# Four adjacent W2 rows to a partition, with W1 and b1 columns taken at a stride of four

### Which function is being tuned?

```python
def _L0_ffn_ref(hidden_states, Wr, W1, b1, W2, b2):   # E, D, F = 8, 128, 512
    x = hidden_states.reshape(b * s, d)
    router_probs = jax.nn.softmax(x @ Wr, axis=-1)
    expert_idx = jnp.argmax(router_probs, axis=-1)
    p_max = jnp.max(router_probs, axis=-1, keepdims=True)
    def expert_mlp(w1, bb1, w2, bb2):
        h = jax.nn.gelu(x @ w1 + bb1, approximate=False)
        return h @ w2 + bb2
    outs = jax.vmap(expert_mlp)(W1, b1, W2, b2)
    onehot = jax.nn.one_hot(expert_idx, e, dtype=x.dtype)
    return (p_max * jnp.einsum('te,etd->td', onehot, outs)).reshape(b, s, d)

xn = _layernorm(x, axis=-1)
s = _L0_attn_ref(xn, norm_weight, w_qkv, temperature, w_out)   # attention over channels
x = x + s * _silu(_L0_ffn_ref(xn, Wr, W1, b1, W2, b2))
```

### Which lines change?

The hidden units are dealt to the four chunks in another way. Before, chunk c held units 128c to 128c+127; after, it holds units c, c+4, c+8 and so on. So W2 is loaded with rows 4f to 4f+3 of an expert on partition f (2 KB that lie together in device memory, where there were four pieces of 512 bytes), and the stationary operands taken from W1 and b1 in SBUF have a stride of four elements (16 bytes) between columns, where they had a stride of one. The products, their number and shapes, and the slices of `w2s` that they read are the same. The load of W1 into SBUF is unchanged.

```diff
+        w1_by_c = [w[:].rearrange("d (f c) -> d c f", c=FC) for w in w1r]
+        b1_by_c = b1s[:].rearrange("e (f c) -> e c f", c=FC)
...
-            sp.dma_start(w2s[:].rearrange("f (e c d) -> f e c d", e=E, c=FC),
-                         w2.rearrange("e (c f) d -> f e c d", c=FC)).then_inc(w2_in, 16)
+            sp.dma_start(w2s[:].rearrange("f (e r) -> f e r", e=E),
+                         w2.rearrange("e (f c) d -> f e (c d)", c=FC)).then_inc(w2_in, 16)
...
             for c in range(FC):
-                last = t.matmul(b1_ps[:, c, :], b1s[:, c * P:(c + 1) * P], of_e[:], start=True, stop=True)
+                last = t.matmul(b1_ps[:, c, :], b1_by_c[:, c, :], of_e[:], start=True, stop=True)
...
                 for c in range(FC):
-                    last = t.matmul(hT_ps[odd][:, c * P:(c + 1) * P], w1r[k % RING][:, c * P:(c + 1) * P],
+                    last = t.matmul(hT_ps[odd][:, c * P:(c + 1) * P], w1_by_c[k % RING][:, c, :],
                                     xTs[k % XT_RING][:], start=True, stop=True)
```

### What did one profiled run look like?

How to read it: one execution, slowest core, us unless ns; L and a number is a source line. 1 busy time by engine, 2 the same in 40 slices (tenths; PEclk the granted TensorE clock), 3 DMA queues, 4 the chain that set the end, 5 groups by cost and what they waited for, 6 DMA issues and landing times.

```text
span 80.7 us, 2131 instructions
## 1 busy us (share of the span) xinstructions
PE 66.0 (82%) x559; PEld 60.9 (75%) x559; DVE 57.5 (71%) x260; ACT 52.0 (64%) x163; POOL 47.0 (58%) x68
## 2 busy tenths in 40 slices
PE   4999858749595957999999999999999999997000
PEld 4986438648481844999999999999999999986000
DVE  2279796975026752984899999889998885788840
ACT  0625829601024498688899999998999978774300
POOL 6970419600576867768677568687544455334550
PEclk9999999999659999999999999999999999999995
DMA  0995999992593257347566566564353400010110
GB/s 7 287 322 166 311 292 293 343 414 119 171 380 72 69 120 226 86 173 189 98 178 162 167 177 187 166 187 164 96 149 131 149 32 31 4 41 32 41 32 1
DMA packets 8413, 12.65 MB, mean 157 GB/s; under 512 B 1295, under 2 KB 3986, under 8 KB 8400
## 3 DMA queue, kind: packets, MB, share of 16 engines
q1 hardware_dynamic: 5984, 9.59, 38.0%
q0 software_dynamic: 1216, 2.38, 11.1%
q10 hardware_dynamic: 1200, 0.53, 2.3%
HBM read 10.32 MB, written 2.36 MB: 157 GB/s over the span
## 4 chain that ended last, share of the span: by engine, by line
PE 41%; issue 21%; POOL 18%; DVE 12%; ACT 4%; POOLq 1%; ACTq 0%; DVEq 0%
POOL out_dram L392 17%; PE bank L1007 8%; PE bank L1025 8%; PE bank L861 4%; PE bank L848 3%; PE bank L956 2%; PE bank L999 2%; PE bank L953 1%; PE bank L869 1%; PE bank L1016 1%; PE bank L944 1%; DVE in_slot L528 1%; PE bank L936 1%; ACT prob L821 1%; PE bank L1018 1%
## 5 line engine op out<-in xcount | busy, mean ns | idle before, releaser
L392 POOL DMA_INDIRECT out_dram<-xg,to_row x19 | 19.1, 1006 | 15.0 <-DVE xg L654 12.3
L762 ACT ACTIVATE gs<-bank,b1t 128x128 f32<-128x128 f32 x76 | 23.0, 367 | 4.6 <-PE bank L1025 4.1
L384 POOL DMA_INDIRECT xg<-token_rows,from_row x19 | 18.3, 963 | 10.9 <-issue 5.5
L1007 PE MATMUL bank<-xTs,w1r 128*128 128x128 f32 x152 | 20.2, 277 | 0.3 <-DVE xTs L601 0.3
L1025 PE MATMUL bank<-w2s,gs 128*128 x152 | 20.0, 275 | 0.0
L1007 PEld LDWEIGHTS bank<-xTs,w1r 128*128 128x128 f32 x152 | 18.4, 192 | 0.6 <-DVE xTs L601 0.5
L1025 PEld LDWEIGHTS bank<-w2s,gs 128*128 128x128 f32 x152 | 18.5, 191 | 0.0
L771 ACT ACTIVATE th<-zs,xg 128x128 f32<-128x128 f32 x19 | 7.7, 405 | 2.5 <-DVE zs L632 2.3
L747 ACT ACTIVATE xns<-xg 128x128 f32<-128x128 f32 x16 | 7.9, 500 | 0.3 <-issue 0.3
L626 DVE SCALAR_TENSOR_TENSOR sg<-bank,xg,sg 128x128 f32<-128x128 f32 x19 | 6.5, 345 | 1.4 <-ACT sg L753 1.4
L1016 PE MATMUL bank<-mat_hi,xT_hi 128*128 128x256 f32 x19 | 6.9, 366 | 0.6 <-DVE sg L626 0.6
(11 more groups left out here) (157 smaller groups left out, 105.3 us busy)
## 6 DMA issues: line engine op xcount, KB each, us to landing
w1r<-in_L_ffn_W_dram SPq DMA_DIRECT2D x19, 256.0 KB
token_rows<-xe SPq DMA_DIRECT2D x2, 544.0 KB, 4.7
xe<-in_L_attn_x_dram SPq DMA_DIRECT2D x2, 256.0 KB, 3.5
xe<-in_L_attn_x_dram ACTq DMA_DIRECT2D x2, 256.0 KB, 4.6
b2s<-in_L_ffn_b_dram SPq DMA_DIRECT2D x1, 512.0 KB, 6.2
xg<-token_rows,from_row POOLq DMA_INDIRECT x19
out_dram<-xg,to_row POOLq DMA_INDIRECT x19, 2.4
wqkv<-in_L_attn_w_qkv_dram SPq DMA_DIRECT2D x1, 192.0 KB
```

The costliest lines, as they stand in the source:

```text
L384: gather = g.indirect_dma_start(xg[:, k, :], None, rows, At(ap=from_row[:, k:k + 1], axis=0))
L392: scatter = g.indirect_dma_start(out_v, At(ap=to_row[:, k:k + 1], axis=0), xg[:, k, 0:P], None, bounds_check=T - 1, oob_is_err=False)
L762: last = a.activation(gs[odd][:, c * P:(c + 1) * P], hT_ps[odd][:, c * P:(c + 1) * P], ACT.Gelu, bias=b1t[:, c, k:k + 1])
L1007: last = t.matmul(hT_ps[odd][:, c * P:(c + 1) * P], w1r[k % RING][:, c * P:(c + 1) * P], xTs[k % XT_RING][:], start=True, stop=True)
```

### How fast was the old version?

| quantity | before |
|---|---|
| median of 3 runs | 84.21 us (83.44 to 85.64) |
| profiled execution | 82.57 us, its span 80.7 us |
| PE (matmul) busy | 66.0 us, 82% of the span |
| DVE, ACT, POOL busy | 57.5, 52.0, 47.0 us |
| DMA packets | 8413, 12.65 MB |
| SyncE's queue | 5984 packets, 9.59 MB |
| chain that ended last | PE 41%, issue 21%, POOL 18%, DVE 12%, ACT 4% |

### What did the forecast say?

The prediction took ScalarE's attention-norm steps to bound the first normalisation and TensorE the loop, about 2.25 us a turn. With the strided loads hidden, 84.21 - 0.1 = 84.1 us, range 82.9 to 86.8 us.

### What happened to the run time?

Slower: a run takes 20.3% more time than it did.

The change made the kernel slower: 99.73 us (median of 4 runs, 99.24 to 99.81) against 83.82 us for the kernel before (4 runs, 82.23 to 85.64), a ratio of 1.203 with a 95% interval of 1.186 to 1.219. The profiled span went from 80.7 to 97.9 us. Some executions of one kernel take a few per cent longer than its others, at a lower granted clock, so where two kernels differ by 2% or less the fastest execution of each is given too.

A forecast was written before the change was run, and what follows sets the result against it.

The forecast's parts named there:

- the price of the strided W1 loads: TensorE's W1 weight loads at a 16-byte stride: may cost some 32 ns a load, expected to stay hidden.
- The size: Some 32 ns extra per strided W1 load, from slot-table loads every 57.5 ns against 25 ns for adjacent weights.
- The hiding: In TensorE's W1 instructions, the extra load time was expected to stay hidden under each product's 111 ns.
- The rival: Unhidden float32 W1 loads: 32 ns on 152 instructions, 4.9 us on the path, 89.1 us; slower by over 2%: 0.25.
- The gain side: W2 load before the loop: about 2 us less, table and first gather up to 2 us sooner, 0 to 0.3 us on path.

### Why was the prediction wrong?

**The main cause.** The kernel became slower because float32 weight loads whose columns lie 16 bytes apart start every 230 ns, where those with adjacent columns start every 111 ns; there are eight such loads in a turn of a loop that TensorE paces, so a turn went from 2.25 to 3.22 us. With that stride alone, in the kernel before, the time was 99.73 us, that of the full change. With the new W2 layout alone it was 83.29 us, beside 82.70 us for the kernel before (fastest executions 82.61 and 82.55 us).

**The step that failed** was the price of the strided W1 loads: "a stride may cost some 32 ns a load, which I expect to stay hidden under the 111 ns of each product". Both halves of it were wrong.

- *The size.* The 32 ns came from the loads of another table of the kernel, with a stride of 8 bytes and 2-byte elements (57.5 ns each, against 25 ns for adjacent ones). They were the nearest row, but not the same case, in two ways: two columns still lay in each 16 bytes, and in the change only one does; and the type was another, for at the same 8 bytes the float32 loads of W1 came every 118 ns, 7 ns over the adjacent ones and not 32. The loads of W1 start every 118, 174 and 230 ns at strides of two, three and four. Their 128 columns touch 64, 96 and 128 pieces of 16 bytes, which is 56 ns more for each 32 pieces, about 1.8 ns a piece. At a stride of four the extra was 119 ns, not 32. That the pieces, and not the distance between the columns, set the price is not shown, as both grow alike up to a stride of four. The Trainium skill bears on this under "SBUF — State Buffer", in the table "Specifications (TRN2)": lines of 16 bytes, with two hits in each needed for the full rate. The runs agree: two columns in each line cost 118 against 111 ns, and one in each line costs 230. A sentence of that page's section on the DMA port swizzle, that one can stride "for free" by "4 fp32", does not hold for these loads if it is read as a stride of four: that measured 2.07 times the spacing, and the measurement decides.
- *The hiding.* It was assumed that a load has slack beneath a product of 111 ns. It had none even at 118 ns: the turn of the kernel with a stride of two grew by 0.05 us, which is 8 x 7 ns. The trace before held a warning. The eight products for the bias b1 move 23 columns instead of 128 and yet took 1.04 us, with 263 ns for one, so (1.04 - 0.263) / 7 = 111 ns apart, like those of W1. With the full change and half the columns moving, the W1 loads still started every 230 ns. So in these runs the load sets the spacing, with adjacent columns already, and the product moving 128, 64 or 23 columns adds nothing to it. By the Trainium skill, "TensorE: Matmul & The Clock Gate", section "Back-to-back issue gap", the spacing in a stream of load and product pairs is set by both. The runs show the load's part, as only the load changed and the spacing doubled; none has a product long enough to show the other.

**The rival had the right path and the wrong price.** It was said that if nothing hides the load, it is all on the path, since the last scatter follows the loop: 4.9 us, for 89.1 us. The path was right. At 119 ns instead of 32, and for the 17 tiles of the loop, it is 8 x 17 x 0.119 = 16.2 us, and between the first and the last W1 product the time grew by 16.6 us (42.6 to 59.2). The first two tiles come ahead of other waits: their sixteen W1 products took 3.97 us instead of 2.02, but the third tile's began only 1.1 us later (33.58 against 32.45 us), 0.4 us of which was there at the first (27.48 against 27.06 us). The top of the range, 86.8 us, was drawn around the assumption that the load stays hidden.

**The gain side came out as forecast.** It was said that W2 would arrive about 2 us sooner, at about 410 instead of 290 GB/s, and take the table of rows and the first gather along, with 0 to 0.3 us of it on the path. With the W2 layout alone the DMA rate from 8 to 12 us was 400 to 410 GB/s instead of 293 to 310, W2 landed in 10.1 us instead of 12.8, the gather began at 19.19 instead of 20.95 us, and the first normalisation at 25.67 instead of 25.70 us. Its reason isn't confirmed in the form that was given (4096 pieces become 1024): the trace has the same 8413 packets with either layout, and 9437 with pieces of 1 KB. With those pieces of 1 KB, in the kernel with a stride of two, W2 took 13.3 us, no less than with 512 bytes. The shorter transfer at 2 KB is shown; why it is shorter is not.

### What carries over to other kernels?

Before a float32 stationary operand is taken with a stride, count the 16-byte pieces that its columns touch in a partition: here 64 cost 118 ns, 96 cost 174 and 128 cost 230, against 111 ns adjacent, on every load of 128 columns. The count does not carry over to other types: float16 loads that also touch 64 pieces came every 57.5 ns in this kernel. Strides above four were not run. A layout that makes a transfer tidier and is paid for in a TensorE loop must be priced in that loop first; a transfer that nothing waits for (W2, 2.8 us shorter) gives nothing back. If a strided deal is wanted, two columns in each 16 bytes kept most of the speed (84.24 us against 99.73).

### What did the runs show that was not expected?

The strided load takes the same time at either clock, and the adjacent one does not. In the full change the eight loads of b1, also at a stride of 16 bytes, ran at a granted clock of 0.50 (1.2 GHz); with the full change and half the columns moving in the W1 products they ran at 1.00 (2.4 GHz). TensorE had been partly idle from 8 to 18 us in the full change (6.84 us busy of 10), but about as much in the kernel before (6.98 us), where the clock stayed at 1.00 until 20 us. The windows of the stretch of either run, first the full change (us, busy us of PE, PEld, DVE, ACT and POOL with instructions, granted clock, DMA share, GB/s):

```profile
19.60:21.60 2.00, 2.00 (x9) 1.94 (x8) 0.00 (x0) 0.38 (x1) 1.69 (x2) 0.50 0.41 117
```
```profile
19.80:21.40 1.60, 1.60 (x7) 1.60 (x8) 0.00 (x0) 0.24 (x1) 1.29 (x2) 1.00 0.00 0
```

And the eight loads in the timeline of the weight loads of the second of these runs:

```profile
19.77 1.94 PEld L946 LDWEIGHTS bank<-of_e,b1s 8*128 8x128 f32 x8 [0.35 <-issue]
```

Both took 1.94 us for eight, which with 0.324 us for one is 231 ns between starts. With adjacent b1 columns the same eight loads took 0.96 us in the kernel before, at a clock of 1.00, and 1.78 us in the kernel in which W1 alone is strided, at a clock of 0.50 from 19.1 to 20.9 us. Its loads of b1, in the timeline of the weight loads:

```profile
19.12 1.78 PEld L944 LDWEIGHTS bank<-of_e,b1s 8*128 8x128 f32 x8 [0.35 <-issue]
```

With 0.328 us for one (the median) that is 207 ns between starts, against 111 ns at the full clock. The loop shows the same within one run. Here are eight strided loads of W1 and the eight adjacent loads of the second product behind them, at a granted clock of 0.50 (32 to 38 us, half the columns moving):

```profile
34.52 1.94 PEld L1009 LDWEIGHTS bank<-xTs,w1r 128*128 128x128 f32 x8 [0.57 <-DVE xTs L603]
36.36 1.80 PEld L1027 LDWEIGHTS bank<-w2s,gs 128*128 128x128 f32 x8
```

and the same two at 1.00, in the full change:

```profile
33.58 1.94 PEld L1009 LDWEIGHTS bank<-xTs,w1r 128*128 128x128 f32 x8 [0.51 <-DVE xTs L603]
35.43 0.99 PEld L1027 LDWEIGHTS bank<-w2s,gs 128*128 128x128 f32 x8
```

The adjacent loads went from 0.99 to 1.80 us and the strided ones stayed at 1.94. So the stride doubles the time of these loads at the full clock and adds about a tenth at half of it. That fits a limit in the reading of SBUF rather than in the array's own steps, but no run tests it.
